# Attention on 8 cores: the row maxima are subtracted by eight matmuls with a repeated maximum column, instead of a transpose, a masked spread and two matmuls with ones

## The diff under test

The maxima are taken negated, into 8 columns per half-buffer (`mx` is 128x2x8 instead of 128x2x128). After the transposed scores, and after a low-rank matmul where one stands in the slot, TensorE adds to each of the 8 tiles a matmul whose weights are the tile's maximum column repeated 128 times (a stride of zero) and whose data is the identity. The transpose of the maxima, the masked spread on VectorE, the two matmuls with ones and their tiles and semaphores are gone; the transposed scores now wait for the maxima themselves.

```diff
-AT_MT = 6
...
-        mx = sb("mx", [128, 2, 128], BF16, TB + 35328)
-        rmx = sb("rmx", [128, 4, 128], BF16, TB + 35840)
+        mx = sb("mx", [128, 2, 8], BF16, TB + 35328)
...
-            def turn_max(H):
+            def less_max(H):
+
                 hh = H % 2
-                e.wait_ge(s_mx, H + 1)
-                e.transpose(ps[:, hh * 1024:hh * 1024 + 64].bitcast(BF16), mx[:, hh, :],
-                            ident).then_inc(s_mt, 1)
+                for t in range(8 * hh, 8 * hh + 8):
+                    ins = e.matmul(ps[:, t * 128:(t + 1) * 128],
+                                   mx[:, hh, t % 8:t % 8 + 1].broadcast_to([128, 128]), ident,
+                                   start=False, stop=True, skip_group_check=True)
+                ins.then_inc(s_B, 1)
 
             def scores_t(H):
                 g, hh = divmod(H, 2)
-                e.wait_ge(s_r, H + 1)
+                e.wait_ge(s_mx, H + 1)
                 e.wait_ge(s_kb, 2 * g + 2)
                 for j in (2 * hh, 2 * hh + 1):
                     e.matmul(ps[:, j * 512:(j + 1) * 512],
                              kst[32 * j:32 * j + 32, (g // 4) % 2, g % 4, :],
                              qbd[32 * j:32 * j + 32].rearrange("p i e -> p (i e)"),
                              start=True, stop=False, skip_group_check=True)
-                for j in (2 * hh, 2 * hh + 1):
-                    ins = e.matmul(ps[:, j * 512:(j + 1) * 512], ones[32 * j:32 * j + 32, :],
-                                   rmx[32 * j:32 * j + 32].rearrange("p i e -> p (i e)"),
-                                   start=False, stop=True, skip_group_check=True)
-                ins.then_inc(s_B, 1)
...
-                H = hit(s, S0 + AT_MT, HP, NH)
-                if H is not None:
-                    turn_max(H)
                 for u in LOW_AT.get(s, ()):
                     low_rank(u)
+                if k is not None and 1 <= k <= NH:
+                    less_max(k - 1)
                 if s < DENSE:
                     dense(s)
...
             def row_max(H):
                 hh = H % 2
                 e.wait_ge(s_A, H + 1)
-                dst = mx[:, hh, 64 * hh:64 * hh + 64].rearrange("p (j c) -> p j c", j=2)[:, :, 0:4]
-                e.reduce_max(dst, ps[:, hh * 1024:(hh + 1) * 1024].rearrange(
-                    "p (j i e) -> p j i e", j=2, i=4), axis=AX.X).then_inc(s_mx, 1)
-
-            def max_rows(H):
-                hh = H % 2
-                p0 = 64 * hh
-                e.wait_ge(s_mt, H + 1)
                 if H >= 2:
                     e.wait_ge(s_B, H - 1)
-                mt = ps[p0:p0 + 64, hh * 1024:hh * 1024 + 64].bitcast(BF16)
-                e.tensor_tensor(rmx[p0:p0 + 64], mt.unsqueeze(1).broadcast_to([64, 4, 128]),
-                                mask[p0:p0 + 64, 4:8].unsqueeze(2).broadcast_to([64, 4, 128]),
-                                ALU.mult).then_inc(s_r, 1)
+                e.reduce_max(mx[:, hh, :], ps[:, hh * 1024:(hh + 1) * 1024].rearrange(
+                    "p (t e) -> p t e", t=8), axis=AX.X, negate=True).then_inc(s_mx, 1)
...
-                H = hit(s, S0 + AT_MT + 1, HP, NH)
-                if H is not None:
-                    max_rows(H)
```

More of the change, by code:

```diff
@@ L136, in build_program @@
     identin = nc.dram_tensor("identin", [128, 128], BF16, kind="ExternalInput").ap()
-    maskin = nc.dram_tensor("maskin", [128, 8], BF16, kind="ExternalInput").ap()
+    maskin = nc.dram_tensor("maskin", [128, 4], BF16, kind="ExternalInput").ap()
     lscin = nc.dram_tensor("lscin", [17, 1], F32, kind="ExternalInput").ap()
@@ L190, in build_program @@
         ident = sb("ident", [128, 128], BF16, TB + 80384)
-        ones = sb("ones", [128, 128], BF16, TB + 80640)
-        mask = sb("mask", [128, 8], BF16, TB + 80896)
+        mask = sb("mask", [128, 4], BF16, TB + 80896)
         bvs = sb("bvs", [128, 8], F32, TB + 80928)
@@ L260, in build_program @@
         s_mx = sem("mx")
-        s_mt = sem("mt")
-        s_r = sem("r")
         s_B = sem("B")
@@ L655, in values @@
                     if g == 0:
-                        e.wait_ge(s_zero, 2)
-                        e.wait_ge(s_ones, 2)
+                        e.wait_ge(s_zero, 1)
+                        e.wait_ge(s_ones, 1)
                     else:
@@ L805, in dve_prog @@
             e.wait_ge(s_dm, 96)
-            e.memset(mx, 0.0).then_inc(s_zero, 1)
             e.wait_ge(s_l1e, 4)
             e.memset(pa[:, :], 0.0).then_inc(s_zero, 1)
-            e.wait_ge(s_zero, 2)
+            e.wait_ge(s_zero, 1)
             def row_max(H):
@@ L960, in pool_prog @@
             e.memset(epsc, EPS).then_inc(s_eps, 1)
-            e.memset(ones, 1.0).then_inc(s_ones, 1)
             for o in range(16):
@@ L1096, in _constants @@
     p = np.arange(128)
-    mask = np.zeros((128, 8), dtype=np.float32)
+    mask = np.zeros((128, 4), dtype=np.float32)
     for i in range(4):
         mask[:, i] = (p // 8) % 4 == i
-        mask[:, 4 + i] = -1.0 * (p % 32 == i)
     lsc = np.full((17, 1), 2.0, dtype=np.float32)
```

## What the kernel has to compute

```python
def _L0_attn_ref(x, Wq, bq, Wk, bk, Wv, bv):     # attention among the 128 entries of d, per token
    q = jnp.einsum('bse,edh->bsdh', x, Wq) + bq   # 32 heads
    k = jnp.einsum('bse,edh->bsdh', x, Wk) + bk   # 8 heads
    v = jnp.einsum('bse,edh->bsdh', x, Wv) + bv
    k = jnp.repeat(k, SCALE, axis=-1)
    v = jnp.repeat(v, SCALE, axis=-1)
    scores = jnp.einsum('bsdh,bseh->bsde', q, k) / np.float32(np.sqrt(D))   # D = 128
    attn = jax.nn.softmax(scores, axis=-1)
    out = jnp.einsum('bsde,bseh->bsdh', attn, v)
    return out.reshape(x.shape[:-1] + (EMB,))

xn = _layernorm(x, axis=-1)
x = x + attn(xn) + ffn(xn)     # ffn: 4096x4096 dequantized 4-bit weights, plus a rank-16 term
```

## The kernel as it stood

| what | before |
|---|---|
| runs, us | 2182.52, 2180.08, 2423.36 |
| profiled execution: time, span of the slowest core | 2170.67 us, 2169.1 us |
| spans of the 8 cores | 2140.1 to 2169.1 us |
| mean granted TensorE clock of the cores | 0.962 to 0.969 |
| busy share: TensorE, VectorE, ScalarE, GpSimd | 89%, 49%, 26%, 28% |
| TensorE busy from 1500 to 1700 us | 188.49 of 200 us |

### One profiled run, no edit

One profiled execution on the slowest core, in us unless ns is written; L12 is line 12 of the kernel. 1 busy time (PEld: TensorE's weight loads), 2 busy tenths in 40 slices (PEclk: granted clock), 3 DMA queues, 4 the chain that ended last, 5 costly groups with the idle time before them and its releaser, 6 DMA issues.

```text
span 2169.1 us, 34863 instructions; the slowest of 8 cores (2140.1 to 2169.1 us)
## 1 busy us (share of the span) xinstructions
PE 1940.7 (89%) x11776; PEld 814.5 (38%) x11776; DVE 1070.3 (49%) x1337; ACT 570.7 (26%) x562; POOL 606.1 (28%) x560
## 2 busy tenths in 40 slices
PE   0889797997999999999999999998999999889998
PEld 0444243433444444433333333333333333333343
DVE  2765242432004211466666666765666666756521
ACT  1655000000100001233333333432433433423300
POOL 0000000000000000243343444453455455555443
PEclk9999898988999999999999999999999999999999
DMA  8566958888017711234444444443544544554442
GB/s 202 194 219 188 231 197 205 267 256 267 20 59 230 241 39 49 79 107 119 117 121 127 127 127 136 131 133 116 165 131 127 171 137 131 162 163 135 140 140 68
DMA packets 183293, 324.07 MB, mean 149 GB/s; under 512 B 76626, under 2 KB 104530, under 8 KB 169682
## 3 DMA queue, kind: packets, MB, share of 16 engines
q1 hardware_dynamic: 138624, 282.71, 41.0%
q0 software_dynamic: 4112, 25.45, 6.0%
q10 hardware_dynamic: 40386, 13.69, 2.7%
HBM read 254.41 MB, written 84.41 MB: 156 GB/s over the span
## 4 chain that ended last, share of the span: by engine, by line
PE 67%; DMA 18%; DVE 6%; issue 4%; ACT 2%; POOL 2%; SPq 1%; DVEq 0%; POOLq 0%; ACTq 0%
PE pd L595 34%; PE ps L529 11%; PE ps L551 9%; DMA out<-fy 3%; PE ps L621 3%; DMA wraw<-wq 3%; PE pa L663 2%; DMA vd<-stg 2%; DMA xt<-xin 2%; DMA lsc<-lscin 2%; PE ps L643 1%; ACT xns L893 1%; DMA kd<-stg 1%; PE ps L509 1%; DVE stats L693 1%
## 5 line engine op out<-in xcount | busy, mean ns | idle before, releaser
L595 PE MATMUL pd<-ffw,xnT 128*128 128x512 fp8e4 x4096 | 982.8, 388 | 2.6 <-DVE tt L842 2.4
L595 PEld LDWEIGHTS pd<-ffw,xnT 128*128 128x128 bf16 x4096 | 372.6, 99 | 501.4 <-issue 151.1
L815 DVE TENSOR_REDUCE mx<-ps 128x8 bf16<-128x1024 f32 x256 | 313.0, 1223 | 284.9 <-PE ps L621 284.6
L931 ACT ACTIVATE et<-ps 128x1024 bf16<-128x1024 f32 x256 | 261.5, 1021 | 663.9 <-PE ps L643 663.9
L529 PE MATMUL ps<-ring,xnT 128*128 128x512 bf16 x1536 | 338.0, 383 | 22.8 <-DVE stg L716 18.3
L551 PE MATMUL ps<-xnT,ring 128*128 128x512 bf16 x1024 | 232.7, 391 | 39.3 <-ACT stg L908 23.8
L1010 POOL TENSOR_TENSOR qbd<-qst,mask 128x512 bf16<-128x512 bf16 x128 | 133.1, 1040 | 384.7 <-PE ps L643 384.7
L529 PEld LDWEIGHTS ps<-ring,xnT 128*128 128x128 bf16 x1536 | 151.1, 99 | 209.3 <-issue 32.3
L825 DVE TENSOR_TENSOR rmx<-ps,mask 64x512 bf16<-64x512 bf16 x256 | 175.6, 686 | 97.1 <-PE ps L630 95.2
L1018 POOL TENSOR_TENSOR xr<-xr,tt 128x512 f32<-128x512 f32 x128 | 170.4, 1333 | 135.4 <-DVE tt L842 135.4
L716 DVE TENSOR_TENSOR stg<-ps,bias 128x512 bf16<-128x512 f32 x64 | 43.8, 690 | 319.4 <-PE ps L529 230.7
(11 more groups left out here) (57 smaller groups left out, 1174.9 us busy)
## 6 DMA issues: line engine op xcount, KB each, us to landing
wraw<-wq SPq DMA_DIRECT2D x64, 1024.0 KB, 7.2
xt<-xin SPq DMA_DIRECT2D x16, 2048.0 KB, 9.7
raw<-qt SPq DMA_DIRECT2D x64, 512.0 KB, 4.5
xr<-xin SPq DMA_DIRECT2D x128, 256.0 KB, 3.3
out<-xr SPq DMA_DIRECT2D x128, 256.0 KB, 2.2
fy<-out SPq DMA_DIRECT2D x62, 256.0 KB, 4.1
out<-fy SPq DMA_DIRECT2D x62, 256.0 KB, 3.6
od<-avs ACTq DMA_DIRECT2D x512, 18.0 KB
```

Source lines behind the costliest of these rows:

```text
L595: ins = e.matmul(pd[u % 3][:, :], xnT[:, k, m * 128:(m + 1) * 128], ffw[:, hb % 3, c % 4, q * 512:(q + 1) * 512], start=(c == 0 and q == 0 ...
L815: e.reduce_max(dst, ps[:, hh * 1024:(hh + 1) * 1024].rearrange("p (j i e) -> p j i e", j=2, i=4), axis=AX.X).then_inc(s_mx, 1)
L931: e.activation(et[:, hh * 1024:(hh + 1) * 1024], ps[:, hh * 1024:(hh + 1) * 1024], AF.Exp, scale=INVSQ).then_inc(s_ex, 1)
```

## On the chip

Run time went up by 0.79%.

| | before | after |
|---|---|---|
| median, us | 2181.3 | 2198.4 |
| ratio after/before, 95% interval | | 1.0079, 1.0056 to 1.0102 |
| profiled execution: time, span of the slowest core, us | 2170.67, 2169.1 | 2196.75, 2195.2 |
| spans of the 8 cores, us | 2140.1 to 2169.1 | 2173.3 to 2195.2 |
| TensorE busy (share of the span) | 1940.7 us (89%) | 2000.1 us (91%) |

The kernel became 17 us slower, 0.8%. The two profiled executions lie 26 us apart, more than the medians: the first 850 us, whose work on TensorE the change doesn't touch, ran at a mean granted clock of 0.95 before and 0.92 after. In some executions the cores of one die ran at a lower granted clock (2423.36 us before, 2310.02 us after); the ratios leave these out, and where a profile has such a die, the cores of the other are read.

What follows compares the result with a forecast made beforehand. TensorE was taken to bound the stage, busy 188.49 of 200 us. 115 - 74 - 58 - 20 = -37 us if all waits go, -11 us with two thirds of the 78; about -27 us taken: 2155 us, range 2128 to 2200.

Steps and rivals of the forecast that it cites:

- the removed matmuls: Attention steps on TensorE: two matmuls with ones, 0.22 us, and the transpose, 0.07 us, go; 74 us less over 256 steps.
- the 41 us forecast: Attention steps on TensorE: 115 us for added matmuls less 74 us for those taken out, as longer undelayed steps.
- the 68 us in the forecast: Attention steps: part of the 78 us of waits and clock loss that the forecast's sum counted as gone.
- The added matmuls: Attention steps on TensorE: eight whole-array matmuls of 128 columns, 0.056 us each, 0.45 us a step, 115 us over 256 steps.
- the forecast's strongest rival: Stride-zero weights load slower: eight matmuls cost 0.90 us, 230 us in all, time near 2260 us; slower by over 2%: 0.17.
- The waits taken away: TensorE's waits in attention: 47.0 us for the spread and 11.2 us for the maxima; most of 58 us expected to go.
- 20 us of lowered clock: Dense matmuls after long waits: six took 2.67 us, otherwise 1.40 us; fewer waits were estimated to give 20 us back.
- the 78 of the forecast: Attention steps: 58 us of waits plus 20 us of clock loss, the most the change could take away.
- VectorE's relief: VectorE beside TensorE's chain: its lost spread, however long, counts only where TensorE waits for it.

## Looking back

### Why the prediction was wrong in its sign

The forecast was 27 us faster, 2155 us; the change made the kernel 17 us slower (2181.3 to 2198.4 us, ratio 1.0079 with an interval of 1.0056 to 1.0102). Two steps of the forecast failed. It took 74 us off for the removed matmuls, but some 22 us of that were spent side by side with a low-rank matmul that stayed; so the 255 steps of attention, where nothing delays them, became 62 us longer instead of the 41 us forecast. And it took the waits that went away for time won, while 36 of their 58 us came back as waits for GpSimd and ScalarE; so only 43 us of delay went instead of the 68 us in the forecast. 62 - 43 = 19 us, near the measured 17.

- **The added matmuls: right.** The forecast put the eight matmuls at 0.45 us by the spacing of the first stage's transposes, 0.056 us, less 0.29 us for the two matmuls with ones and the transpose, or 0.16 us a step, 41 us in all. A step without a low-rank matmul went from 3.99 to 4.15 us. That the repeated column might load slower was the forecast's strongest rival; its load takes 99 ns, as a contiguous one does.

- **The removed matmuls: wrong, 22 us were missed.** The forecast took the two matmuls with ones for a cost of their own, 0.22 us in every step. They used 64 of the array's 128 rows, and in 106 of the 255 steps the low-rank matmul of the ffn (17 rows, 512 columns) ran beside them on other rows: together 0.22 us, as the ones alone. Removing the ones saved nothing there. The eight new matmuls use all rows, so nothing runs beside them, and the low-rank matmul now costs its own 0.21 us; such a step went from 3.99 to 4.35 us. That is some 0.2 us more than the others, in 106 steps 22 us. The Trainium skill's page "TensorEngine Tiling (Array Packing)", section "Key Properties", says that different tiles of the array can execute weight loads and matmuls in parallel; the trace agrees, with the 0.22 us. With the low-rank matmul cut to a quarter of its columns the kernel before stayed where it was (0.9987 of its time, interval 0.9949 to 1.0024), while the changed kernel fell from 1.0079 to 1.0008 of it.

- **The waits taken away: right about who waited, wrong that the time would be kept.** The forecast took 58 us of waits for the spread and the maxima, and 20 us of lowered clock, to be gone, and put 68 of the 78 us into its sum. Those waits did go, to under 1 us. But 41 of the 47 us for the spread stood in the step of a normalization of the attention output or the one behind it, and there a second chain runs beside: GpSimd's late additions to stored blocks, which wait for a store (3.2 to 4.5 us in the group looked at) and a reload (3.0 to 3.4 us), and hold up the masked k behind them. In one group of 16 steps both kernels ended the normalization at 1558.2 us, and that chain reached the masked k at 1574.0 us before and at 1575.4 us after, though TensorE had waited 2.53 us for the spread in between in the one and not at all in the other. The waits for masked k grew from 21.5 to 46.3 us. The forecast left that wait out of its sum altogether. In the first 134 steps, with one to three such additions in a group, the time beyond what the steps take undelayed fell by 42 us; in the other 121, with four to seven, it fell by 1 us.

- **The same, tried with that chain out of the way.** With the late additions set further apart, the waits for masked k were 5.5 us or less with and without the change. The changed kernel then took 0.9789 of the time of the kernel before, and the kernel without the change 0.9861, so the change was a gain. Undelayed steps were as long as ever, so it was the round trip through memory and not the longer steps that made GpSimd late. The delays that the change took away there, 76 us, are close to the 78 of the forecast by luck in part: they were 45 us of idle time and 30 us of the rest, not 58 and 20.

- **A smaller piece: 11 us in 7 new waits for ScalarE.** TensorE's value matmuls now wait up to 3.5 us for the eviction of the attention output; this wait was 0.2 us before. The three longest, 8.9 us, stand behind a normalization that is followed in VectorE's queue by the splitting of dense weights: the cast of these weights on ScalarE waits for the splitting, and the eviction stands behind the cast. In the same three steps TensorE had waited 4.74, 4.09 and 2.66 us for the spread before. The first of them before (VectorE's splitting, then TensorE's wait) and after (ScalarE's cast, then TensorE's wait):

```profile
1122.60 1.56 DVE L750 TENSOR_SCALAR ffw<-raw 128x1024 uint8<-128x1024 uint8 x1
...
1125.01 0.61 PE L638 MATMUL ps<-qbd,kst 32*128 32x512 bf16 x2 [4.74 <-DVE rmx L825]
```

```profile
1130.88 1.91 ACT L898 ACTIVATE ffw<-ffw 128x2048 fp8e4<-128x2048 uint8 x1 [6.01 <-DVE ffw L742]
...
1134.33 0.42 PE L656 MATMUL pa<-et,vt 128*9 128x128 bf16 x8 [3.47 <-ACT avs L917]
```

So the longest of these waits, too, stand where a wait had been taken away. The 11.2 us stayed with the late additions set apart; no run changed them by themselves.

- **The lowered clock: 20 us forecast, and about that much came.** The 43 us of delay that went were 23 us of TensorE's idle time (58 us removed, 25 us come back at GpSimd and 11 us at ScalarE) and 20 us of the rest. Of these 20 us, 11 us are dense matmuls more than 0.25 us apart, as they are at the lower clock; the others were not told apart.

- **VectorE's relief: right that it would not count by itself.** VectorE lost 165 us of busy time and the kernel got slower; of its work only the 58 us in which TensorE had waited for it could count.

What stays open: the wider spacing and the smaller low-rank matmul were not run together. That the change would be worth some 30 us where the late additions do not hold it up and the low-rank matmul costs nothing is an estimate, the sum of the two comparisons (16 and 15 us). What delays the shorter ScalarE waits was not followed.

### What to carry to other kernels

A matmul on part of the array's rows has a price that depends on its neighbours: before it is replaced by one on the whole array, look in the chain for what runs beside it, since that becomes visible when the partner is gone. A wait that is taken away is kept only if no other chain arrives at the same time; follow the next-longest wait of the same steps, here a store and a reload through memory, and a cast behind VectorE's splitting, and ask what time it would reach if the first wait were not there. Here that second chain was the better place to work: setting the late additions further apart gave 1.4% before the change and 2.9% after it.

### What the runs showed of the hardware

A weight load from one column with a stride of zero took as long as a contiguous one (99 ns each), and eight such loads with matmuls of 128 columns ran 0.056 us apart, as the first stage's transposes did. A matmul of 17 rows and 512 columns beside two of 32 rows each on other rows took 0.22 us with them, as the two did alone; by itself it took 0.21 us.

Before the change, a wait of 3.86 us was followed by six dense matmuls in 2.67 us at a granted clock of 0.50 (1.2 GHz); at 1.00 (2.4 GHz) six took 1.40 us. After it, the wait of 6.67 us was followed by 14 dense matmuls in 4.13 us at a mean granted clock of 0.74; at 1.00 they took 3.02 us. With the waits for masked k nearly gone (41 us less) the steps took 57 us less, 11 us of it in dense matmuls that ran more than 0.25 us apart.
